# A cross-attention and top-2 expert kernel: the last mixes on TensorE, and a new order in front of the expert steps

## The chip, the cores and the metric

The kernel runs on one core of one Trainium2 chip. The metric is the device time of one execution in microseconds. PE is TensorE, DVE VectorE, ACT ScalarE, POOL GpSimd; SP (SyncE) issues the plain DMAs.

## What is computed

x and ctx are (4, 256, 256) in float32; there are 1024 tokens of 256 values, 16 experts and one shared expert of inner size 352.

```python
x = x + fp8_roundtrip(layernorm(x)) @ fp8_roundtrip(ctx) + mask
t = layernorm(x)
weights, indices = top_k(softmax(t @ gate_w.T), 2)
for e in range(16):
    y += swiglu(t, w1[e], w3[e], w2[e]) * w_e        # inner size 176
out = x + y + swiglu(t, sw1, sw3, sw2)
```

## The kernel before

Four batches b of two 128-token tiles each go through the same stages, and each engine's order is written out by hand as a list of calls. Engines wait for each other through semaphores, so whatever stands behind a waiting instruction on its engine waits too.

**Front.** Per batch: fp8 rounding (round_x, round_ctx), attention on PE, attend and moments on DVE, root on POOL, normalise on ACT, two transposes (turn_t), gate_logits, then choose (DVE: the top 2), prefix (PE: matmuls of 16 to 32 columns that rank the tokens of an expert) and slots (DVE: each token's place in its expert's tile of 128). POOL writes the rows to these places in x_slots, one indirect DMA per tile and choice (place, L308, 16 of them). An expert's first 128 tokens fill tile e; tokens beyond go to spill tiles 16 to 30, by a second pass (spill_slots on DVE, spill on POOL, L320, 14 of them). spill_ready (L658) writes the smaller slot number into the row's own record, once all first-pass rows are placed.

Between these stand the shared expert's matmuls. n is batch times 3 plus a third of its inner size: shared_up(n) on PE (L872, 4 matmuls, 8 records), shared_silu(n) on ACT (L419), shared_mul(n) on DVE (L604); shared_down(b) (L885, 6 matmuls, 12 records) needs three of them, and add_z(b) adds the result to x1 (L609). shared_up(n) needs shared_mul(n-2), since it writes the same PSUM bank.

Expert weights are float32. For experts 0 to 7 the up product uses them as they are ("raw", L990). All other products split a weight into a high part (ACT: up_hi, L377, and down_hi, L382 and L385) and the rest (DVE: up_lo, L590, and down_lo, L596 and L597), as fp32r, and sum three products (L1001, L1028 to L1032). down_hi(e) writes one of six slots of stack_hi, so it waits for down_lo(e-6).

**Expert steps.** step(s) for s = -2 to 31 has tile s+2 transposed, tile s+1 in its up product, tile s in its hidden transpose and tile s-1 in its down product. On PE: tr(s+2) (L979), up(s+1), hT(s) (L1014), down(s-1). On DVE: xT_lo(s+2) (L770, from tile 8 on; up(s+2) needs it), h(s+1) (L779), hT_lo(s) (L782; hT(s+1) needs it), then LO_AT[s] low halves from the list LO_LATER. On ACT: x(s+2) (L481), down_hi(s+14) in steps -2 to 1, silu(s+1) (L488), hT_hi(s) (L493), dup(s+1) (L497), and the copy of y (L503) into one of four slots, which POOL scatters (L326). shared_down(2) stands on PE between step(-2) and step(-1). Spill tiles may use any expert, so up(16) waits for the last up_lo.

**Tail.** The last three shared_up and shared_down(3) follow on PE. SP waits for all scatters and loads the y pairs of the four batches (L257). mix(b) on DVE (L689) multiplies four 128x256 blocks of y rows by their gate weights, one after the other, and adds them to x1; SP stores the result.

In the trace hidden values (h, silu) carry the name q_ctx, whose memory they reuse, and x1 is x.

The lists that the change touches:

```python
HI_UPS = tuple(range(E))
LO_AT = {-1: 1, **{s: 2 - s % 2 for s in range(RAW)}, **{s: 1 for s in range(RAW, E - 1)}}
LO_LATER = tuple((part, e) for e in range(RAW + 2, E) for part in ("up", "down")) + tuple(("up", e) for e in range(RAW))
```

## Time and profile before

| what | value |
|---|---|
| median of 3 timed runs | 157.44 us (157.23 to 157.49) |
| the profiled execution, whole | 156.51 us |
| its span, first to last instruction | 154.8 us |
| PE busy | 119.8 us (77%) |
| DVE busy | 111.9 us (72%) |
| ACT busy | 95.0 us (61%) |
| POOL busy | 86.1 us (56%) |
| mean granted clock of PE | 0.968 |

The span is 1.7 us shorter than the execution's own time. Busy shares are averages over stages with different limits. The seams between stages say more: the front ends, and the steps begin, at about 70 us; the last expert matmul is at 137 us; what follows is the tail.

### The profile page before, as it was taken

To read this page: it belongs to the slowest core of one execution; us is meant where nothing else is said; L and a number is where in the kernel's file an instruction comes from. 1 tells how busy PE (TensorE), PEld (TensorE's weight loads), DVE (VectorE), ACT (ScalarE), POOL (GpSimd) and SP (SyncE) were. 2 spreads that over 40 slices of the span, in tenths; PEclk is the share of its full clock that TensorE was granted. 3 is DMA by queue.
4 is the path that set the end of the run, shared out by engine and by line. 5 is a ranking of instruction groups with operands and counts; after the bars stand their busy time and mean duration, and the time that the engine had idled before them with its cause. 6 is when DMAs were issued, how large, how long until landed. Compare 5 with 4: busy or idle time off the path is not lost.

```text
span 154.8 us, 2762 instructions
## 1 busy us (share of the span) xinstructions
PE 119.8 (77%) x737; PEld 101.0 (65%) x737; DVE 111.9 (72%) x319; ACT 95.0 (61%) x261; POOL 86.1 (56%) x119
## 2 busy tenths in 40 slices
PE   0266024996995899889999999988999999887710
PEld 0124012874884678666687899978999999875500
DVE  1977899869956949967898899994656555413694
ACT  3343972961758769787875667774667776665000
POOL 6799604208367776287757778885455555561000
PEclk9999999999998579999999999999999999999996
DMA  5899999999999992452134347443433210002963
GB/s 176 271 386 387 319 331 320 254 404 397 403 395 397 403 349 84 132 62 56 48 91 128 103 135 168 137 114 105 121 91 76 79 48 5 0 0 67 373 244 132
DMA packets 21359, 30.14 MB, mean 195 GB/s; under 512 B 7288, under 2 KB 15676, under 8 KB 21216
## 3 DMA queue, kind: packets, MB, share of 16 engines
q1 hardware_dynamic: 17328, 24.68, 47.3%
q0 software_dynamic: 4016, 5.29, 12.5%
q8 instruction: 6, 0.10, 0.3%
q14 instruction: 9, 0.07, 0.1%
HBM read 20.43 MB, written 13.33 MB: 218 GB/s over the span
## 4 chain that ended last, share of the span: by engine, by line
PE 52%; DVE 23%; issue 7%; POOL 6%; DMA 5%; ACT 4%; DVEq 0%; POOLq 0%; SPq 0%; ACTq 0%
PE bank L1001 14%; PE bank L872 8%; PE bank L990 4%; PE bank L1014 4%; PE bank L979 4%; DVE x L689 4%; PE bank L885 4%; DVE r L560 2%; DMA lo_raw<-y_pairs 2%; PE bank L1032 2%; PE bank L1028 2%; PE bank L1031 2%; PE bank L1029 2%; PE bank L1030 2%; PE bank L857 2%
## 5 line engine op out<-in xcount | busy, mean ns | idle before, releaser
L326 POOL DMA_INDIRECT y_pairs<-mx,ints x31 | 35.0, 1128 | 21.7 <-ACT mx L503 12.5
L872 PE MATMUL bank<-r,sw 128*128 128x256 f32 (+1 forms) x96 | 26.8, 433 | 2.7 <-DVE h_plain L604 2.7
L1001 PE MATMUL bank<-w_hi,xT 128*128 (+1 forms) x92 | 24.0, 342 | 1.1 <-DVE w_lo L590 1.1
L872 PEld LDWEIGHTS bank<-r,sw 128*128 128x128 f32 (+1 forms) x96 | 19.3, 209 | 7.7 <-DVE h_plain L604 3.9
L308 POOL DMA_INDIRECT x_slots<-r x16 | 16.3, 1020 | 9.7 <-issue 5.0
L488 ACT ACTIVATE q_ctx<-bank 128x176 f32<-128x176 f32 x31 | 9.8, 317 | 15.3 <-PE bank L1001 12.4
L320 POOL DMA_INDIRECT x_slots<-r,ints x14 | 14.7, 1047 | 7.0 <-issue 3.7
L779 DVE TENSOR_TENSOR q_ctx<-q_ctx,bank 128x176 f32<-128x176 f32 x31 | 10.4, 337 | 10.4 <-ACT q_ctx L488 9.7
L392 ACT ACTIVATE r<-x,small 128x256 f32<-128x256 f32 x16 | 8.7, 593 | 14.3 <-POOL small L300 14.3
L1001 PEld LDWEIGHTS bank<-w_hi,xT 128*128 128x128 f32 x92 | 14.9, 189 | 1.5 <-issue 1.3
L1001 PE MATMUL bank<-w_lo,xT 128*128 (+1 forms) x46 | 14.8, 322 | 0.0
L590 DVE TENSOR_TENSOR w_lo<-lo_raw,w_hi 128x704 fp32r<-128x704 f32 x16 | 14.1, 884 | 0.0
L782 DVE TENSOR_TENSOR hT<-bank,hT 128x256 fp32r<-128x256 f32 x31 | 13.2, 425 | 1.0 <-ACT hT L493 1.0
L770 DVE TENSOR_TENSOR xT<-bank,xT 128x256 fp32r<-128x256 f32 x23 | 9.7, 421 | 5.8 <-ACT xT L481 5.8
L1014 PE MATMUL bank<-ident,q_ctx 128*128 128x128 f32 x62 | 12.1, 275 | 0.7 <-DVE hT L782 0.7
L885 PE MATMUL bank<-sw,h_plain 128*128 128x256 f32 (+1 forms) x48 | 11.2, 382 | 1.7 <-issue 1.0
L493 ACT ACTIVATE hT<-bank 128x256 fp32r<-128x256 f32 x31 | 11.9, 384 | 0.4 <-PE bank L1014 0.4
L503 ACT ACTIVATE mx<-bank 128x256 f32<-128x256 f32 x31 | 11.4, 367 | 1.1 <-PE bank L1032 1.1
L979 PE MATMUL bank<-ident,xg 128*128 128x128 f32 x62 | 11.8, 272 | 0.0
L1028 PE MATMUL bank<-w_hi,hT 128*128 128x256 f32 (+1 forms) x31 | 11.3, 365 | 0.4 <-DVE hT L782 0.4
L377 ACT ACTIVATE w_hi<-lo_raw 128x704 fp32r<-128x704 f32 x16 | 11.6, 778 | 0.0
L885 PEld LDWEIGHTS bank<-sw,h_plain 128*128 128x128 f32 (+1 forms) x48 | 8.9, 190 | 3.5 <-issue 1.4
(139 smaller groups left out, 306.6 us busy)
## 6 DMA issues: line engine op xcount, KB each, us to landing
lo_raw<-weights_dram SPq DMA_DIRECT2D x16, 480.0 KB, 11.9
x_slots<-lo_raw SPq DMA_DIRECT2D x1, 4144.0 KB, 23.3
xg<-x_slots SPq DMA_DIRECT2D x31, 128.0 KB
...
```

The source lines that it names most:

```text
L308: pool.indirect_dma_start(x_slots, bass.IndirectOffsetOnAxis(ap=pos[:, i, k:k + 1], axis=0), r1[:, i, :], None, bounds_check=MAXT * P - 1, ...
L320: pool.indirect_dma_start(x_slots, bass.IndirectOffsetOnAxis(ap=spill_i[:, q:q + 1], axis=0), r1[:, i, :], None, bounds_check=MAXT * P - 1 ...
L326: pool.indirect_dma_start(y_dram, bass.IndirectOffsetOnAxis(ap=dest_of[:, j:j + 1], axis=0), yo[:, j % YSLOT, :], None, bounds_check=TOPK ...
L493: a.activation(hT_hi[:, s % 2, :], hT_ps[:, 0:D], ACT.Copy).then_inc(hT_hi_made, 1)
L590: v.tensor_tensor(w_lo[:, c], lo_raw[:, c], w_hi[:, up_cols(e, WROW)].bitcast(F32), ALU.subtract).then_inc(lo_up_made, 1)
L782: v.tensor_tensor(hT_lo[:, s % 2, :], hT_ps[:, 0:D], hT_hi[:, s % 2, :].bitcast(F32), ALU.subtract).then_inc(hT_split, 1)
L872: last = mm(up_ps[n % 2][0:m, part * S:(part + 1) * S], sw[:, w0:w0 + m], xT_all[:, b, c, :], start=(c == 0), stop=(c == DC - 1))
L885: last = mm(z_ps[:, h * D:(h + 1) * D], h_plain[0:m, sh_slot(SHK * b + k), h * P:(h + 1) * P], sw[0:m, w0:w0 + D], start=(k == 0), stop=(k ...
L979: last = tr(xT_ps[n % 2][:, c * P:(c + 1) * P], xg[:, n % XSLOT, c * P:(c + 1) * P], ident[:, :])
L1001: last = mm(to, half[:, n % 2, c * P:(c + 1) * P], wt[:, bass.ds(e * row + c * UP, UP)], start=(q == 0), stop=(q == 3 * DC - 1))
L1014: last = tr(hT_ps[:, c * P:(c + 1) * P], hbuf[:, s % 2, c * P:(c + 1) * P], ident[:, :])
L1028: mm(o, hT_hi[:, n % 2, 0:P], w_hi[:, bass.ds(e * WROW + d0, D)], start=True, stop=False)
```

## The change

The mixes of batches 2 and 3 go from DVE to PE. ACT makes, for each of their four tiles and two choices, a diagonal matrix of the gate weights (row_diag). PE multiplies the y rows by it into PSUM (mix_rows): for batch 3 on top of shared_down(3)'s sums, for batch 2 in a bank of its own. DVE adds the result to x1 (add_rows, add_last). mix(0) and mix(1) stay on DVE. The smaller slot numbers of the second pass go to first_of, and POOL copies them into the records. The orders of all four engines in front of the steps are new; three low halves and five high up halves move into the steps.

```diff
-HI_UPS = tuple(range(E))
-LO_AT = {-1: 1, **{s: 2 - s % 2 for s in range(RAW)}, **{s: 1 for s in range(RAW, E - 1)}}
-LO_LATER = tuple((part, e) for e in range(RAW + 2, E) for part in ("up", "down")) + tuple(("up", e) for e in range(RAW))
+HI_UPS = (0, 1, 2, 3, *range(RAW, E), 4, 5, 6, 7)
+LO_AT = {-1: 1, **{s: 2 for s in range(RAW)}, **{s: 1 for s in range(RAW, E - 2)}}
+LO_LATER = (("down", RAW), *((part, e) for e in range(RAW + 1, E) for part in ("up", "down")), *(("up", e) for e in range(RAW)))
...
+            root(B + 2)
             place(0, 1)
-            root(B + 2)
             place(1, 0)
+            place(1, 1)
+            pool.wait_ge(slots_made, 2)
+            place(2, 0)
             root(B + 3)
-            place(1, 1)
-            for b in range(1, B):
+            place(2, 1)
+            place(3, 0)
+            place(3, 1)
+            for b in range(2, B):
                 place_batch(b)
             pool.wait_ge(spill_made, 1)
             for b in range(B):
                 pool.wait_ge(x_placed[b], 16 * 2 * TOPK)
+            link(g.tensor_copy(pos[:, 1:NT, 0], first_of))
             for q in range(TOPK * (NT - 1) - 4):
                 spill(q)
...
+            def row_diag(b):
+                for i in (2 * b, 2 * b + 1):
+                    for k in range(TOPK):
+                        last = a.activation(w_diag[:, i - 4, k, :], ident[:, :], ACT.Copy, scale=weight[:, i, k:k + 1])
+                last.then_inc(diag_made, 1)
...
+            shared_silu(1)
             normalise(B + 2)
-            shared_silu(1)
             shared_silu(2)
             keep_xT(4)
             keep_xT(5)
             down_hi(2)
+            shared_silu(3)
             normalise(B + 3)
             down_hi(3)
-            shared_silu(3)
             keep_xT(6)
             keep_xT(7)
             down_hi(4, 5)
-            up_hi(0, 1)
+            up_hi(0)
+            shared_silu(4)
             act.wait_ge(chosen_made, B)
             a.activation(logits, logits_ps, ACT.Copy).then_inc(logits_kept, 1)
             down_hi(6, 7)
-            up_hi(2, 3)
-            shared_silu(4)
-            up_hi(4, 5, 6)
             shared_silu(5)
-            up_hi(7, 8, 9)
+            up_hi(1, 2, 3)
             shared_silu(6)
+            up_hi(8, 9)
             down_hi(8, 9, 10)
+            shared_silu(7)
             up_hi(10)
-            shared_silu(7)
             down_hi(11)
-            up_hi(11)
             shared_silu(8)
-            up_hi(12, 13, 14, 15)
+            up_hi(11, 12, 13, 14)
...
+                if s in (2, 3, 4, 5, 6):
+                    up_hi((15, 4, 5, 6, 7)[s - 2])
...
+            act.wait_ge(weights_made, 1)
+            shared_silu(LAST_BATCH + 2)
+            row_diag(2)
+            row_diag(3)
...
+                v.tensor_tensor(first_of, pos[:, rest, 0], spill_i.rearrange("p (i k) -> p i k", k=TOPK)[:, :, 0], ALU.min) \
+                    .then_inc(spill_made, 1)
...
+            def add_rows(b):
+                dve.wait_ge(rows_mixed, b - 1)
+                dve.wait_ge(z_added, b + 1)
+                xb = x1[:, 2 * b:2 * b + 2, :].rearrange("p h d -> p (h d)")
+                v.tensor_tensor(xb, xb, rows_ps[b][:, :], ALU.add).then_inc(mixed, 2)
+
+            def add_last(h):
+                dve.wait_ge(rows_mixed, B - 2 + h)
+                xi = x1[:, NT - 2 + h, :]
+                v.tensor_tensor(xi, xi, last_ps[h][:, h * D:(h + 1) * D], ALU.add).then_inc(mixed, 1)
...
+            round_ctx(3)
             slots(0)
-            round_ctx(3)
+            shared_mul(0)
             attend(2)
             attended_moments(2)
-            shared_mul(0)
+            choose(1)
             round_x(3)
-            choose(1)
             shared_mul(1)
+            slots(1)
             attend(3)
             attended_moments(3)
             shared_mul(2)
-            slots(1)
             choose(2)
             slots(2)
             shared_mul(3)
-            down_lo(0)
+            down_lo(0, 1)
             add_z(0)
+            down_lo(2)
             choose(3)
-            down_lo(1)
+            down_lo(3)
             slots(3)
-            down_lo(2, 3, 4)
             shared_mul(4)
-            down_lo(5)
+            down_lo(4)
             shared_mul(5)
-            down_lo(6)
+            down_lo(5, 6)
             overflow_tiles()
             spill_slots()
+            shared_mul(6)
             add_z(1)
-            spill_ready()
             down_lo(7)
-            shared_mul(6)
+            link(v.memset(hbuf, 0.0))
+            shared_mul(7)
             up_lo(8)
-            shared_mul(7)
-            down_lo(8)
             shared_mul(8)
-            link(v.memset(hbuf, 0.0))
-            up_lo(9)
+            tile_experts()
             add_z(2)
-            down_lo(9)
-            tile_experts()
...
-            mix(2)
-            add_z(B - 1)
-            mix(B - 1)
+            add_rows(2)
+            add_last(0)
+            add_last(1)
...
+            def mix_rows(b, h, to, first):
+                for k in range(TOPK):
+                    last = mm(to[:, h * D:(h + 1) * D], w_diag[:, 2 * b + h - 4, k, :], y_buf[:, b, h, k, :],
+                              start=(first and k == 0), stop=(k == TOPK - 1))
+                return last
...
-                        last = mm(z_ps[:, h * D:(h + 1) * D], h_plain[0:m, sh_slot(SHK * b + k), h * P:(h + 1) * P],
-                                  sw[0:m, w0:w0 + D], start=(k == 0), stop=(k == SHK - 1))
+                        last = mm((z_ps if b < B - 1 else last_ps[h])[:, h * D:(h + 1) * D], h_plain[0:m, sh_slot(SHK * b + k), h * P:(h + 1) * P],
+                                  sw[0:m, w0:w0 + D], start=(k == 0), stop=(k == SHK - 1 and b < B - 1))
...
+            prefix(1)
             attention(3)
             turn_t(4)
             turn_t(5)
-            prefix(1)
             gate_logits(4)
             gate_logits(5)
             shared_up(3)
+            prefix(2)
             shared_down(0)
             turn_t(6)
             turn_t(7)
-            prefix(2)
             gate_logits(6)
             gate_logits(7)
+            shared_up(4)
             prefix(3)
-            shared_up(4)
             shared_up(5)
...
+                pe.wait_ge(diag_made, b - 1)
+                pe.wait_ge(y_loaded[b], 16)
+                mix_rows(b, 0, rows_ps[b], True)
+                mix_rows(b, 1, rows_ps[b], True).then_inc(rows_mixed, 1)
+            pe.wait_ge(diag_made, B - 2)
+            pe.wait_ge(y_loaded[B - 1], 16)
+            for h in range(2):
+                mix_rows(B - 1, h, last_ps[h], False).then_inc(rows_mixed, 1)
```

Three places in the orders. On PE, around prefix(3), ahead of shared_up(4); before:

```order
L857 MATMUL bank<-gate,r 128x16 [waits chosen_made,xT_made]
L857 MATMUL bank<-gate,r 128x16
L857 MATMUL bank<-gate,r 128x16 [waits chosen_made,xT_made]
L857 MATMUL bank<-gate,r 128x16
L896 MATMUL bank<-first_bf,ones_bf 128x32 [waits ranks_read,chosen_made]
L898 MATMUL bank<-picked,lower 128x32
L900 MATMUL bank<-picked,ones_bf 128x32 x6
L898 MATMUL bank<-picked,lower 128x32
L900 MATMUL bank<-picked,ones_bf 128x32 x6
L902 MATMUL bank<-picked,ones_bf 128x16 x2
L872 MATMUL bank<-r,sw 128x256 [waits sh_made]
L872 MATMUL bank<-r,sw 128x256 x3
```

and with the change:

```order
L882 MATMUL bank<-gate,r 128x16 [waits chosen_made,xT_made]
L882 MATMUL bank<-gate,r 128x16
L882 MATMUL bank<-gate,r 128x16 [waits chosen_made,xT_made]
L882 MATMUL bank<-gate,r 128x16
L897 MATMUL bank<-r,sw 128x256 [waits sh_made]
L897 MATMUL bank<-r,sw 128x256 x3
L927 MATMUL bank<-first_bf,ones_bf 128x32 [waits ranks_read,chosen_made]
L929 MATMUL bank<-picked,lower 128x32
L931 MATMUL bank<-picked,ones_bf 128x32 x6
L929 MATMUL bank<-picked,lower 128x32
L931 MATMUL bank<-picked,ones_bf 128x32 x6
L933 MATMUL bank<-picked,ones_bf 128x16 x2
```

The four matmuls of shared_up(4) now stand ahead of the prefix matmuls, which wait for choose(3).

On DVE, from add_z(2) to step 0, before:

```order
L609 TENSOR_TENSOR x<-x,bank 128x512 [waits sd_done]
L596 TENSOR_TENSOR w_lo<-lo_raw,w_hi 128x256 [waits hi_down_made]
L597 TENSOR_TENSOR w_hi<-hi_raw,stack_hi 128x256
L666 TENSOR_TENSOR tables<-wide,halves 1x240
L668 TENSOR_REDUCE wide<-tables 1x15 [waits dve_link]
L669 TENSOR_SCALAR ex_row<-wide 1x15 [waits dve_link]
L779 TENSOR_TENSOR q_ctx<-q_ctx,bank 128x176 [waits silu_made]
L590 TENSOR_TENSOR w_lo<-lo_raw,w_hi 128x704 [waits hi_up_made]
L779 TENSOR_TENSOR q_ctx<-q_ctx,bank 128x176 [waits silu_made]
L782 TENSOR_TENSOR hT<-bank,hT 128x256 [waits hT_hi_made]
L596 TENSOR_TENSOR w_lo<-lo_raw,w_hi 128x256 [waits hi_down_made]
L597 TENSOR_TENSOR w_hi<-hi_raw,stack_hi 128x256
```

and with the change:

```order
L682 TENSOR_TENSOR tables<-wide,halves 1x240
L684 TENSOR_REDUCE wide<-tables 1x15 [waits dve_link]
L685 TENSOR_SCALAR ex_row<-wide 1x15 [waits dve_link]
L630 TENSOR_TENSOR x<-x,bank 128x512 [waits sd_done]
L804 TENSOR_TENSOR q_ctx<-q_ctx,bank 128x176 [waits silu_made]
L617 TENSOR_TENSOR w_lo<-lo_raw,w_hi 128x256 [waits hi_down_made]
L618 TENSOR_TENSOR w_hi<-hi_raw,stack_hi 128x256
L804 TENSOR_TENSOR q_ctx<-q_ctx,bank 128x176 [waits silu_made]
L807 TENSOR_TENSOR hT<-bank,hT 128x256 [waits hT_hi_made]
L611 TENSOR_TENSOR w_lo<-lo_raw,w_hi 128x704 [waits hi_up_made]
L617 TENSOR_TENSOR w_lo<-lo_raw,w_hi 128x256 [waits hi_down_made]
L618 TENSOR_TENSOR w_hi<-hi_raw,stack_hi 128x256
```

add_z(2) now follows tile_experts; down_lo(8) stands in step -1 (the first pair of a row that writes w_lo 128x256 and one that writes w_hi), and up_lo(9) and down_lo(9) in step 0 behind hT_lo(0), where up_lo(9) and down_lo(9) used to be done before the steps.

On ACT, steps 1 and 2, before:

```order
L481 ACTIVATE x_plain<-bank 128x256 [waits up_done,tile_in_psum]
L382 ACTIVATE w_hi<-lo_raw 128x256 [waits w_loaded15]
L385 ACTIVATE stack_hi<-hi_raw,small 128x256 [waits lo_down_made]
L488 ACTIVATE q_ctx<-bank 128x176 [waits h_made,up_done]
L493 ACTIVATE hT<-bank 128x256 [waits hT_in_psum]
L497 ACTIVATE q_ctx<-q_ctx 128x48 [waits h_made]
L503 ACTIVATE mx<-bank 128x256 [waits y_done]
L481 ACTIVATE x_plain<-bank 128x256 [waits up_done,tile_in_psum]
L488 ACTIVATE q_ctx<-bank 128x176 [waits h_made,up_done]
L493 ACTIVATE hT<-bank 128x256 [waits y_done,hT_in_psum]
```

and with the change:

```order
L496 ACTIVATE x_plain<-bank 128x256 [waits up_done,tile_in_psum]
L393 ACTIVATE w_hi<-lo_raw 128x256 [waits w_loaded15]
L396 ACTIVATE stack_hi<-hi_raw,small 128x256 [waits lo_down_made]
L505 ACTIVATE q_ctx<-bank 128x176 [waits h_made,up_done]
L510 ACTIVATE hT<-bank 128x256 [waits hT_in_psum]
L514 ACTIVATE q_ctx<-q_ctx 128x48 [waits h_made]
L520 ACTIVATE mx<-bank 128x256 [waits y_done]
L496 ACTIVATE x_plain<-bank 128x256 [waits up_done,tile_in_psum]
L388 ACTIVATE w_hi<-lo_raw 128x704 [waits w_loaded15]
L505 ACTIVATE q_ctx<-bank 128x176 [waits h_made,up_done]
L510 ACTIVATE hT<-bank 128x256 [waits y_done,hT_in_psum]
```

down_hi(15) waits, in the third row of each, for down_lo(9); up_hi(15), a copy of 128x704, now stands in step 2 ahead of silu(3).

## Rows read from the trace of the kernel before

**Rows 1.** Timeline, PE, front: start us, us, engine, line, operation, tiles, count [idle before, releaser].

```profile
37.99 1.97 PE L872 MATMUL bank<-r,sw 128*96 128x256 f32 x8 [1.31 <-DVE h_plain L604]
...
51.00 0.20 PE L896 MATMUL bank<-first_bf,ones_bf 1*128 1x32 bf16 x1 [2.58 <-DVE picked L623]
...
51.59 5.98 PE L872 MATMUL bank<-r,sw 128*128 128x256 f32 x16
```

**Rows 2.** Windows: us, busy of PE, PEld, DVE, ACT, POOL, then clock, DMA share, GB/s.

```profile
49.50:51.00 1.50, 0.00 (x0) 0.00 (x1) 1.43 (x9) 0.77 (x3) 0.97 (x1) 0.50 1.03 403
56.00:57.00 1.00, 1.00 (x6) 0.79 (x5) 0.91 (x3) 1.00 (x2) 0.69 (x2) 0.89 0.99 378
```

**Rows 3.** Timeline, entry into the expert steps and step 4.

```profile
66.93 2.81 ACT L377 ACTIVATE w_hi<-lo_raw 128x704 fp32r<-128x704 f32 x4
...
67.53 2.86 PE L885 MATMUL bank<-sw,h_plain 128*128 128x256 f32 x12 [0.70 <-DVE h_plain L604]
...
70.45 1.35 PE L990 MATMUL bank<-lo_raw,x_plain 128*128 128x352 f32 x4
...
80.61 0.38 PE L979 MATMUL bank<-ident,xg 128*128 128x128 f32 x2
```

**Rows 4.** Timeline of step 2, DVE and ACT.

```profile
78.13 0.34 DVE L779 TENSOR_TENSOR q_ctx<-q_ctx,bank 128x176 f32<-128x176 f32 x1
...
79.56 0.42 DVE L596 TENSOR_TENSOR w_lo<-lo_raw,w_hi 128x256 fp32r<-128x256 f32 x1
...
80.00 0.32 ACT L488 ACTIVATE q_ctx<-bank 128x176 f32<-128x176 f32 x1 [0.70 <-PE bank L990]
...
80.34 0.34 DVE L779 TENSOR_TENSOR q_ctx<-q_ctx,bank 128x176 f32<-128x176 f32 x1
```

**Rows 5.** Timeline, PE's first matmul of an fp32r step: tiles 8, 9, 14, 15, 16.

```profile
87.38 0.57 PE L1001 MATMUL bank<-w_hi,xT 128*128 128x352 f32 x2
...
89.56 0.59 PE L1001 MATMUL bank<-w_hi,xT 128*128 128x352 f32 x2
...
99.55 0.57 PE L1001 MATMUL bank<-w_hi,xT 128*128 128x352 f32 x2
...
101.54 0.57 PE L1001 MATMUL bank<-w_hi,xT 128*128 128x352 f32 x2
...
104.89 0.58 PE L1001 MATMUL bank<-w_hi,xT 128*128 x2 [1.11 <-DVE w_lo L590]
```

**Rows 6.** The tail: timeline rows, one window, then L257, L385 and y landing.

```profile
144.73 2.83 PE L885 MATMUL bank<-sw,h_plain 128*128 128x256 f32 x12 [0.96 <-issue]
...
144.81 5.21 DVE L689 SCALAR_TENSOR_TENSOR x<-lo_raw,small,x 128x256 f32<-128x256 f32 x12 [0.18 <-DMA lo_raw<-y_pairs]
...
149.94 0.68 DVE L609 TENSOR_TENSOR x<-x,bank 128x512 f32<-128x512 f32 x1
...
150.72 1.80 DVE L689 SCALAR_TENSOR_TENSOR x<-lo_raw,small,x 128x256 f32<-128x256 f32 x4
...
143.00:144.00 1.00, 0.77 (x4) 0.28 (x2) 0.00 (x0) 0.20 (x1) 0.00 (x0) 1.00 1.01 365
...
L257 SPq DMA_DIRECT2D lo_raw<-y_pairs x4: 319/429/432, 141.3 to 142.6; - x4
...
DMA to landing us min/median/max: 3.4/5.0/6.4
...
L385 ACT ACTIVATE stack_hi<-hi_raw,small x16: 491/500/508, 34.2 to 75.6; 128x256 fp32r<-128x256 f32 x16
```

**Rows 7.** Timeline of the front, POOL, DVE and SP's queue.

```profile
42.88 0.21 POOL L298 TENSOR_SCALAR small<-small 128x2 f32<-128x2 f32 x1 [2.29 <-DVE small L533]
...
59.11 0.26 DVE L639 TENSOR_TENSOR tables<-bank,wide 128x112 f32<-128x112 f32 x1
...
60.35 0.97 POOL L308 DMA_INDIRECT x_slots<-r  x1 [0.30 <-issue]
...
62.79 0.33 SPq L252 DMA_DIRECT2D xg<-x_slots  x1
```

More of the change, by code:

```diff
@@ L150, in build @@
         spill_i = ints[:, 32:32 + TOPK * (NT - 1)]
+        first_of = ints[:, 48:48 + NT - 1]
         dest_of = ints[:, 64:64 + MAXT]
@@ L508, in _ @@
             a.activation(soft, soft, ACT.Exp).then_inc(exp_made, 1)
-            for n in range(LAST_BATCH, SHK * B):
-                shared_silu(n)
+            shared_silu(LAST_BATCH)
+            shared_silu(LAST_BATCH + 1)
+            act.wait_ge(weights_made, 1)
+            shared_silu(LAST_BATCH + 2)
+            row_diag(2)
+            row_diag(3)
         @block.vector
@@ L656, in spill_slots @@
                 link(v.tensor_reduce(spill_i.rearrange("p (i k) -> p i k", k=TOPK), pair_t[:, rest, :, :], AX.X, ALU.add))
-            def spill_ready():
-                for b in range(B):
-                    dve.wait_ge(x_placed[b], 16 * 2 * TOPK)
-                rest = slice(1, NT)
-                v.tensor_tensor(pos[:, rest, 0], pos[:, rest, 0], spill_i.rearrange("p (i k) -> p i k", k=TOPK)[:, :, 0],
-                                ALU.min).then_inc(spill_made, 1)
+                v.tensor_tensor(first_of, pos[:, rest, 0], spill_i.rearrange("p (i k) -> p i k", k=TOPK)[:, :, 0], ALU.min) \
+                    .then_inc(spill_made, 1)
             def tile_experts():
@@ L1042, in _ @@
             shared_down(B - 1)
+            for b in range(2, B - 1):
+                pe.wait_ge(diag_made, b - 1)
[6 more added lines that the diff above has]
+                mix_rows(B - 1, h, last_ps[h], False).then_inc(rows_mixed, 1)
 def kernel(**inputs):
```

8 lines of the change are left out of this document (7 added, 1 removed).

## The prediction

> **What bounds the kernel now.** I read the page's busy shares and chain first, then windows over the stages, then the timeline of each seam. PE is the busiest engine and leads the chain, so a gain counts only if PE starts its expert steps earlier, runs them closer together, or the tail after its last matmul shortens. There are four places.
>
> (a) Front. In front of the steps PE does shared-expert matmuls in order with small ones that DVE feeds. It stood 1.31 us before shared_up(2), which waited for DVE's shared_mul(0), and 2.58 us before prefix(3), which waited for choose(3) [rows 1]. In the second gap the granted clock fell to its lower level (0.50, which is 1.2 GHz of 2.4) and was back only at 56 us [rows 2]. So shared_up(4) and (5), 16 records, took 5.98 us; at the pace of the 8-record row (1.97) they take 3.9.
>
> (b) Entry. shared_down(2) starts at 67.53, ACT copies four up halves from 66.93 to 69.7, up(0) starts at 70.45, and tr(6), the transpose of tile 6 in step 4, at 80.61 [rows 3].
>
> (c) Loop. A raw step (experts 0 to 7) lasts 2.21 us from h to h. DVE needs nearly all of it when it also makes two low halves: h, hT_lo and an up half take 78.13 to 79.56, and the pair of a down half comes on top, until 80.23 or so [rows 4]. ACT stands 0.70 us idle in it before its silu. An fp32r step lasts 1.99, but up(16) came 3.35 after up(15), since it needs the last up_lo and stood 1.11 us idle for it [rows 5].
>
> (d) Tail. DVE mixes all four batches and adds z, from 144.81 to 152.52, while PE is done at 147.56 [rows 6].
>
> **Front, worked out.** shared_mul(0) moves ahead of attend(2), so shared_up(2) follows shared_up(1) with no gap (-1.3). But attention(3) still needs round_x(3), which ends at 39.7 by DVE's new order as by the old, so PE starts shared_up(3) at 42.0 as before: this gain is spent in one gap. Now prefix(2) stands before shared_down(0). It waits 0.4 for choose(2), which ends at 44.15, and takes 0.45; shared_down(0) starts at 44.65 instead of 43.8, the two turns at 47.25, the gate matmuls behind ACT's copies at 48.2. They end at 49.1, and shared_up(4) follows at once, with prefix(3) behind it. The 2.58 gap is filled. With starts 1.81 apart for an 8-record group at the high clock and 2.60 for shared_down, PE goes: shared_up(4) 49.1, prefix(3) 51.0, shared_up(5) 51.5, count 53.3, shared_up(6) 53.7, shared_down(1) 55.5, shared_up(7) 58.1. shared_up(8) needs shared_mul(6), which DVE now has behind overflow and spill slots. That chain takes 3.7 us (from 59.11 to the free DVE at 62.8 [rows 7]). It starts at 55.7, since shared_mul(5) ends at 54.3 and down_lo(5,6) take 1.35: it ends at 59.4, so shared_up(8) starts at 60.0 and ends at 61.9. After it DVE's add_z, down_lo(7), memset, shared_mul(7), up_lo(8), shared_mul(8) end at 63.2.
>
> What is late next: the x slots. POOL's 16 placings are 1.28 apart with norm work (root) between, and POOL stood 2.29 us for root(B+3) with placings behind it [rows 7]. Now two more placings run in that wait, slots(1) and slots(2) being made earlier; what else is behind root is unmoved: the last placing starts at 58.7 instead of 60.35, and SP issues tile 0's load 2.44 later [rows 7], at 61.1, with 2.3 to land by my estimate (from below 0, from above 3.4, the fastest of the larger y loads [rows 6]). So tile 0 is there at 63.4, behind DVE's 63.2, and shared_down(2) starts at 63.7, against 67.53: **-3.8** (bounds -4.3 and -2.7 by the landing; -1.8 if the clock doesn't stay up). The copy of first_of costs POOL one small operation, 0.2 to 0.7 (its operations of the root chain on 128x2 are of that size, 0.21 for the first [rows 7]), ahead of the spills, which start about 2 us earlier all the same; scatter(4) then lands 0.7 before ACT needs its y slot, the ten spills and then scatters and spills in turn laid out 1.3 apart. It costs nothing; without that cover up to 1 us.
>
> Then up(0) starts at 66.6, 3.85 earlier, and as DVE has neither down_lo(9) nor tile_experts between add_z(2) and h(0), which held h(0) by 0.5, step 2 would begin 4.4 earlier. Two waits take some back. down_hi(15) in step 1 may write its ring slot of stack_hi only after down_lo(9), which was done before the steps and is now DVE's last piece of step 0, behind up_lo(9). ACT reaches it at 71.35, DVE ends it at 72.35: silu(2) is 1.0 late behind it, h(2) and hT_lo(1) with it, and PE stands 0.7 before hT(2) and 0.3 before hT(3). At tr(6), 80.61 before [rows 3], the lead is **3.5**.
>
> **Loop.** Steps 2 to 6 put one up_hi each on ACT. It fits the 0.70 idle (0.71 each when in a row [rows 3]), so ACT's cycle becomes 2.15 to 2.2 against 2.21: no cost, but no lateness is made up either. DVE now has a pair of halves in each of steps 0 to 7 (16 plus one, where it had 13 up to step 7). Its cycle of 2.10 is hidden up to step 5. In step 6 xT_lo(8) comes on top, and DVE, which before had a pair only in every other step and got ahead in between, is not ahead. xT_lo(8) lands at 84.35, and PE wants it at 83.75: +0.65. xT_lo(9), behind up_lo(15) and down_lo(15), costs +0.55, and xT_lo(10), behind two up halves (2.6 us of DVE in a 1.99 step), +0.55. Before, only the second of these cost something, 0.2 (up(9) started 2.18 after up(8), where 1.99 is the period [rows 5]); the sum is **+1.5**. The bounds: 0 if DVE keeps its slack, and +3 if each pair costs its busy time without overlap (2.49 for 2.21 in eight steps, and 0.7 in step 7). I take the middle, since the trace shows DVE's queue running at the overlapped pace.
>
> In exchange the last up_lo is made in step 13, not 14. up(16) needs no wait, 3.35 becomes 1.99: **-1.36** [rows 5]. The bounds are 0 and 1.36; nothing else it waits for comes within 0.9 of it.
>
> **Tail.** DVE keeps mix(0) and mix(1), 8 of the 12 instructions that took 5.21, to 148.3. PE goes on after shared_down(3) at 147.56 with 8 float32 matmuls of 128x256, two records each; 12 records took 2.83, 0.223 from start to start: 8 x 0.445 = 3.56, to 151.1 [rows 6]. Batch 2's result is there at 149.4; batch 3 begins at 149.35, and its y load, the last of four, landed 6.4 after its issue at 142.6, at 149.0 [rows 6]. add_rows(2) (0.68, as L609) is hidden; add_last(1), 128x256 out of PSUM, costs 0.34 to 0.68 by its neighbours (128x176 and 128x512), 0.45 taken: DVE ends at 151.65 instead of 152.52: **-0.85**. ACT's 8 diagonals are bounded above by 0.50 each (128x256 with a pointer scale [rows 6]): from 144.2, 146.2 for batch 2 and 148.2 for batch 3, both ahead of PE, so no cost. Bounds of the tail -1.3 and +0.4 (if the diagonals or y loads hold PE by a microsecond).
>
> **Sum.** -3.5 + 1.5 - 1.36 - 0.85 = -4.2. The profiled execution took 156.51 us, so 152.3; the median of the timed runs is 157.44, 0.93 above it, and I forecast **153.2** there.
>
> **Rivals.**
> 1. The loop costs nothing (20%): ACT's wait for down_lo(9) and DVE's pairs are hidden, if DVE runs more than the 0.1 a step ahead that [rows 4] leave it. -3.9 - 1.36 - 0.85 = -6.1: 151.3.
> 2. The clock still falls in the front (14%). Against it: no long gap is left between 42 and 62, and a gap of 1.31 left the clock up [rows 1, 2]. For it: PE went idle at 48.42 and the clock was down by 49.5, behind a stretch of small matmuls, and the change puts four gaps of 0.2 to 1.0 and such matmuls there. It costs the 2.04 again: 155.3.
> 3. The clock falls for the tail (4%), the one on the other side. PE runs there in bursts between waits for DVE. At 1.2 GHz shared_down(3) and the mixes, 14 matmuls, take 0.445 more each, 6.2 in all, where before only the 6 of shared_down lay there and DVE's mixes hid them: 157.44 - 4.2 + 6.2 = 159.4, slower. It decides from the tenth matmul at the low clock on. Against it: with PE busy 0.77 us in 143 to 144, between two waits, the clock stayed at 1.00 [rows 6]. The Trainium skill (TensorE: Matmul & The Clock Gate, Part 1) says that the gate halves the array's clock when PE has been idle, and gives it back only after sustained work. By that rule moving DVE's work to an engine that has just waited is a risk here; the tail's window so far speaks against it.
> 4. The front doesn't do what it says (12%): the x slots or ACT hold PE until 66, so that only 1.5 of the 3.5 is left: 155.2.
>
> **How the numbers follow.** Forecast 50%, rivals 20, 14, 4 and 12%. The range 150.9 to 155.6 holds the forecast with about 1.5 either way (the bounds of loop and tail), rival 1 and most of 2 and 4. Within 0.2% (0.3 us, about what a measurement of this kernel can tell) needs rival 2 or 4 with a loop cost at its bound: 3%. Slower: rival 3 and the worst corners: 5%. Faster: 92%.
>
> **What the profile will show.** shared_down(2) near 63.7; clock 1.00 through 48 to 57; shared_up(4) and (5) at 1.97 each; up(0) near 66.6; ACT idle before the stack copy of step 1, and PE waits before hT(2), up(8), up(9), up(10) of 0.5 to 0.7; none before up(16); DVE's last add at 0.45 after PE's last matmul. Wrong would be a clock at 0.50 anywhere between the front and 147, waits of PE for xg beyond 1 us, or a loop that costs more than 3.

## The result, and the profile of the changed kernel

The changed kernel takes 154.75 us as the median of four runs (154.57 to 155.65), beside 157.38 (157.23 to 157.49) for the kernel before on the same chip: ratio 0.9845, 95% interval 0.9821 to 0.9869, or 2.4 us less by that ratio and 2.6 between the medians. Medians hold every execution; the ratios leave out those that lie more than 1.5% above the fastest of their kernel. The profiled execution took 154.84, against 156.51 of the one profiled before. The forecast was 153.2: side and range held, and the gain between the medians is 1.6 us short of the point.

Where it went, from marks that both traces have (us; minus is earlier than before):

| mark | before | changed | shift | forecast |
|---|---|---|---|---|
| shared_down(2) | 67.53 | 65.13 | -2.40 | -3.8 |
| tr(6), step 4 | 80.61 | 78.49 | -2.12 | -3.5 |
| up(10) | 91.58 | 90.52 | -1.06 | -2.0 |
| up(16) | 104.89 | 102.49 | -2.40 | -3.4 |
| y loads issued | 141.34 | 138.93 | -2.41 | -3.4 |
| end of DVE's last instruction | 152.52 | 150.94 | -1.58 | -4.2 |

The front first, PE's timeline in the changed kernel (columns as in rows 1):

```profile
49.42 1.97 PE L897 MATMUL bank<-r,sw 128*128 128x256 f32 x8
51.33 0.18 PE L927 MATMUL bank<-first_bf,ones_bf 1*128 1x32 bf16 x1
...
64.85 0.44 PE L1010 MATMUL bank<-ident,xg 128*128 128x128 f32 x2 [2.78 <-DMA xg<-x_slots]
65.13 2.76 PE L916 MATMUL bank<-sw,h_plain 128*128 128x256 f32 x12
67.72 0.39 PE L1010 MATMUL bank<-ident,xg 128*128 128x128 f32 x2
67.94 1.35 PE L1021 MATMUL bank<-lo_raw,x_plain 128*128 128x352 f32 x4
```

And windows of the same trace (columns as in rows 2; the last three numbers are clock, DMA share and GB/s):

```profile
49.50:51.00 1.50, 1.50 (x8) 1.34 (x8) 1.32 (x9) 1.30 (x3) 1.09 (x2) 1.00 1.04 398
56.00:57.00 1.00, 1.00 (x7) 0.87 (x6) 0.90 (x5) 1.00 (x3) 0.69 (x2) 1.00 1.02 390
62.00:65.00 3.00, 0.22 (x2) 0.15 (x2) 2.29 (x6) 3.00 (x6) 1.29 (x2) 1.00 0.44 112
```

The stretch that [rows 1, 2] showed at 0.50, with 16 records in 5.98 us, now runs at 1.00, eight records in 1.97. The gap of 2.58 before prefix(3) is gone. In its place stands one of 2.78 before tile 0's transposes: PE waits for xg, the load of the x slots.

POOL and SP's queue, which [rows 7] showed for before:

```profile
35.86 1.17 POOL L313 DMA_INDIRECT x_slots<-r  x1 [5.20 <-DVE r L656]
37.74 0.22 POOL L303 TENSOR_SCALAR small<-small 128x2 f32<-128x2 f32 x1 [0.72 <-DVE small L554]
...
39.66 1.47 POOL L313 DMA_INDIRECT x_slots<-r  x1 [0.17 <-issue]
...
60.33 0.97 POOL L313 DMA_INDIRECT x_slots<-r  x1 [0.30 <-issue]
...
62.76 1.75 SPq L257 DMA_DIRECT2D xg<-x_slots  x4
```

The last of the sixteen placings starts at 60.33, as before (60.35). SP follows 2.43 later, and the tile is there after 2.1. That is the whole chain of the 2.78.

Steps 1 and 6 to 14, one row of ACT, then PE:

```profile
73.71 0.51 ACT L396 ACTIVATE stack_hi<-hi_raw,small 128x256 fp32r<-128x256 f32 x1 [1.01 <-DVE w_hi L618]
```

```profile
75.30 0.41 PE L1045 MATMUL bank<-ident,q_ctx 128*128 128x128 f32 x2 [0.53 <-DVE hT L807]
...
78.49 0.38 PE L1010 MATMUL bank<-ident,xg 128*128 128x128 f32 x2
...
85.62 0.59 PE L1032 MATMUL bank<-w_hi,xT 128*128 128x352 f32 x2
...
88.00 0.59 PE L1032 MATMUL bank<-w_hi,xT 128*128 128x352 f32 x2
...
90.52 0.59 PE L1032 MATMUL bank<-w_hi,xT 128*128 128x352 f32 x2 [0.26 <-DVE xT L795]
...
100.50 0.57 PE L1032 MATMUL bank<-w_hi,xT 128*128 128x352 f32 x2
...
102.49 0.57 PE L1032 MATMUL bank<-w_hi,xT 128*128 x2
```

ACT waits 1.01 for down_lo(9), up(8) to up(10) come 2.38 and 2.52 apart instead of 1.99, and up(16) follows up(15) by 1.99 where [rows 5] have 3.35.

The tail, timeline of PE and then DVE, and the landing of the y loads (for before, [rows 6]):

```profile
142.31 2.83 PE L916 MATMUL bank<-sw,h_plain 128*128 128x256 f32 x12 [1.01 <-issue]
146.79 3.69 PE L903 MATMUL bank<-lo_raw,hi_raw 128*128 128x256 f32 x16 [1.65 <-DMA lo_raw<-y_pairs]
```

```profile
148.85 0.69 DVE L703 TENSOR_TENSOR x<-x,bank 128x512 f32<-128x512 f32 x1 [3.15 <-issue]
149.66 0.42 DVE L708 TENSOR_TENSOR x<-x,bank 128x256 f32<-128x256 f32 x1
150.52 0.42 DVE L708 TENSOR_TENSOR x<-x,bank 128x256 f32<-128x256 f32 x1 [0.44 <-PE bank L903]
```

```profile
L262 SPq DMA_DIRECT2D lo_raw<-y_pairs x4: 320/429/432, 138.9 to 140.2; - x4
...
DMA to landing us min/median/max: 3.2/5.5/7.7
```

The sixteen records of the mixes take the 3.6 that was worked out, but begin 1.65 after shared_down(3), for want of batch 2's y load. The tail, from the issue of the y loads to the end of DVE, is 12.01 us long here and was 11.18.

### The profile page after: what moved, and what is told of

The parts are those of the page before. It is cut to its first block, busy times and chain, and to the rows that moved or that the text cites. A ratio compares the mean times of both kernels' runs of the same rounds, so it can differ in the third digit from the quotient of the medians.

```text
span 153.1 us, 2794 instructions
## 1 busy us (share of the span) xinstructions
PE 123.0 (80%) x753; PEld 102.7 (67%) x753; DVE 108.9 (71%) x313; ACT 97.6 (64%) x269; POOL 88.1 (58%) x120
## 4 chain that ended last, share of the span: by engine, by line
PE 37%; DVE 22%; POOL 14%; issue 11%; DMA 11%; ACT 3%; SPq 1%; POOLq 0%; DVEq 0%; ACTq 0%
PE bank L1032 13%; POOL x_slots L313 7%; DMA lo_raw<-y_pairs 5%; DVE w_lo L611 4%; PE bank L1010 3%; PE bank L1045 3%; PE bank L903 2%; PE bank L897 2%; DVE r L581 2%; POOL small L304 2%; DVE q_ctx L804 2%; DMA x<-x_dram 2%; PE bank L916 2%; DVE w_lo L617 2%; DMA x_slots<-r 2%
## 5 line engine op out<-in xcount | busy, mean ns | idle before, releaser
L331 POOL DMA_INDIRECT y_pairs<-mx,ints x31 | 35.7, 1152 | 19.4 <-ACT mx L520 11.3
L897 PE MATMUL bank<-r,sw 128*128 128x256 f32 (+1 forms) x96 | 24.5, 407 | 0.8 <-DVE h_plain L625 0.8
L313 POOL DMA_INDIRECT x_slots<-r x16 | 17.1, 1068 | 9.9 <-DVE r L656 5.5
L897 PEld LDWEIGHTS bank<-r,sw 128*128 128x128 f32 (+1 forms) x96 | 17.8, 193 | 4.4 <-DVE h_plain L625 1.2
L514 ACT ACTIVATE q_ctx<-q_ctx 128x48 f32<-128x48 f32 x31 | 7.5, 243 | 6.1 <-DVE q_ctx L804 2.9
```

The source lines that it names most:

```text
L313: pool.indirect_dma_start(x_slots, bass.IndirectOffsetOnAxis(ap=pos[:, i, k:k + 1], axis=0), r1[:, i, :], None, bounds_check=MAXT * P - 1, ...
L331: pool.indirect_dma_start(y_dram, bass.IndirectOffsetOnAxis(ap=dest_of[:, j:j + 1], axis=0), yo[:, j % YSLOT, :], None, bounds_check=TOPK ...
L897: last = mm(up_ps[n % 2][0:m, part * S:(part + 1) * S], sw[:, w0:w0 + m], xT_all[:, b, c, :], start=(c == 0), stop=(c == DC - 1))
```

## The experiments

Times are medians with the range of the runs; each ratio is to the kernel before on the same chip, with its 95% interval. The kernel before took 157.2 us beside experiments 1 to 4, 156.94 beside 5 to 8 and 157.43 beside 9 to 12.

**1 and 2. The tail alone, and the front alone.** tail_only is the kernel before with PE's mixes of batches 2 and 3; front_only is the changed kernel with those mixes back on DVE. Of tail_only's edit, the calls on ACT and DVE (mix_rows and its calls on PE are as in the change):

```diff
+            act.wait_ge(weights_made, 1)
+            shared_silu(LAST_BATCH + 2)
+            row_diag(2)
+            row_diag(3)
...
-            mix(2)
-            add_z(B - 1)
-            mix(B - 1)
+            add_rows(2)
+            add_last(0)
+            add_last(1)
```

> The kernel before with the change's tail alone: batches 2 and 3 mixed on PE, front and loop untouched. The prediction's theory: -0.85 against the kernel before, about 156.5, with PE going from shared_down(3) to the mixes without a wait. The rival that the changed kernel's profile suggests: the y load of batch 2 lands 7.7 us after the first of the four is issued, PE waits 1.7 for it, and the tail is 0.8 longer than with all mixes on DVE, about 158.2. Between them: the wait of 1.7 is chance of one execution and the gain is 0 to 0.5.

> The change without its tail: all four mixes on DVE again, front and loop as changed. If the tail gives its -0.85, this is 0.85 slower than the changed kernel, about 155.6; if the tail costs 0.8 as the one profile reads, it is 0.8 faster, about 154.0; if the tail is worth nothing, 154.75. In each case the first y load is issued near 138.9, as in the changed kernel, 2.4 earlier than before.

tail_only: 157.3 us (155.99 to 158.2), ratio 0.9999 (0.9966 to 1.0032). front_only: 155.87 (155.67 to 156.59), 0.991 (0.9884 to 0.9936). By itself the move of the mixes is worth nothing that ten runs show. They are two groups, five at a mean clock of 0.978 (157.34 to 158.2) and five at 0.987 to 0.989 (155.99 to 157.27), where the kernel before has 0.967 to 0.977 beside them; in the profiled one, of the second group, shared_up(4) and (5) took 5.39 instead of 5.98. So the tie holds a part of the front's clock, which the runs don't take apart from the tail. PE's timeline in tail_only:

```profile
144.92 2.83 PE L918 MATMUL bank<-sw,h_plain 128*128 128x256 f32 x12 [1.02 <-issue]
148.38 3.69 PE L905 MATMUL bank<-lo_raw,hi_raw 128*128 128x256 f32 x16 [0.63 <-DMA lo_raw<-y_pairs]
```

It waits 0.63 for batch 2 and ends DVE's last add 10.98 us after the issue of the loads, against 11.18 in before. front_only has the surprise of the case:

```profile
64.47 0.44 PE L977 MATMUL bank<-ident,xg 128*128 128x128 f32 x2 [2.73 <-DMA xg<-x_slots]
64.74 4.44 PE L883 MATMUL bank<-sw,h_plain 128*128 128x256 f32 x12
```

```profile
65.00:66.00 1.00, 1.00 (x5) 0.86 (x4) 0.00 (x0) 1.00 (x3) 0.87 (x1) 0.70 0.95 141
66.00:68.00 2.00, 2.00 (x7) 1.55 (x6) 0.00 (x0) 0.03 (x1) 1.52 (x2) 0.50 0.68 72
```

The same twelve matmuls that took 2.76 in the changed kernel's profile take 4.44, at the lower clock (0.50, 1.2 GHz), right behind the same wait for tile 0. So the wait can cost 1.7 us beyond its own length.

**3. Placings earlier by their order.** slots(0) ahead of round_ctx(3) on DVE, and place(0, 1) ahead of root(6) on POOL:

```diff
+            slots(0)
             round_ctx(3)
-            slots(0)
...
             place(0, 0)
+            place(0, 1)
             root(B + 2)
-            place(0, 1)
```

> The changed kernel with slots(0) ahead of round_ctx(3) on DVE and place(0,1) ahead of root(B+2) on POOL, as before the change. Theory: POOL's 16 placings pace tile 0. The first starts at 35.0 instead of 35.9 and one more fits ahead of root, so the last starts 1.2 earlier than 60.3, PE's wait of 2.8 for tile 0 shrinks by 1.2, and the time falls to about 153.5. Rival: the later root(B+2) delays batch 2 and what waits behind it, PE's shared-expert chain comes later by as much, and the time stays at 154.7.

154.3 us (153.53 to 155.57), ratio 0.9816 (0.9749 to 0.9882). The last placing was hardly earlier in the profile, 60.06, since POOL stood 1.03 for slots(3) in front of the last four. round_ctx(3), now behind slots(0), made PE stand 1.18 before attention(3)'s matmuls and 0.46 for a table at 39.4; the clock read 0.50 from 44 to 46, and shared_up(3) took 3.66 instead of 1.97. PE's wait for tile 0 shrank to 0.29, but because PE came later (shared_up(7) at 60.73 instead of 58.45), not the tile. So the run says little of the slots themselves.

**4. No wait for the placings.** The first four tiles loaded from x instead of the slots, so that it leaves the wait and the gathered rows of these tiles out:

```diff
-            for b in range(B):
-                sp.wait_ge(x_placed[b], 16 * 2 * TOPK)
             for j in range(MAXT):
+                if j == XSLOT:
+                    for b in range(B):
+                        sp.wait_ge(x_placed[b], 16 * 2 * TOPK)
...
-                sp.dma_start(xg[:, j % XSLOT, :], slot_rows[:, j, 0:D])
+                sp.dma_start(xg[:, j % XSLOT, :], x_rows[0][:, 0:D] if j < XSLOT else slot_rows[:, j, 0:D])
```

> The changed kernel with tiles 0 to 3 loaded from x itself and not from the slots (so these tiles compute on other rows), which frees tile 0 from the placings; the later tiles wait for them as before. Theory: DVE's shared_mul(8) is next, shared_down(2) starts at 63.2 instead of 65.1, and all of the 1.9 is kept to the end: about 152.8. Rival: DVE, which is idle 3.6 before add_z(2) in the changed kernel, and the low halves in the steps take it back, and less than 0.6 is kept: about 154.2.

152.67 us (152.32 to 152.87), ratio 0.9707 (0.9679 to 0.9735), 2.1 us under the changed kernel. shared_down(2) starts at 63.19, behind DVE (idle 1.20), and the clock was 1.00 in it. So the wait for the x slots is the 1.4 us that the front is short of its forecast, and more than that in time.

**5. The changed kernel again.**

> The changed kernel as it is, a second time, beside its variants. If its executions all do the same, 154.75 us and a profile with shared_down(2) at 65.1 at the full clock and PE standing 1.65 us for the y load of batch 2. If the clock falls in some executions in the 2.8 us that PE stands for tile 0 (the front with the DVE mixes showed that, 4.44 us for shared_down(2) instead of 2.76), a profile or some times lie 1.5 us above the fastest.

154.93 us (153.66 to 155.47), ratio 0.9837 (0.9794 to 0.988). Its executions, and those of the other kernels, list the mean clock:

| kernel | mean clock of each execution | PE's wait before tile 0 or shared_down(2), profiled | clock behind it, profiled |
|---|---|---|---|
| changed, first runs and these | 1.00 in 4 (153.66 to 154.84 us), 0.988 or 0.989 in 6 (154.57 to 155.65) | 2.78 and 2.68 | 1.00 and 0.50 |
| y_order, stores_later, halves_early (below) | 1.00 in 5, 0.987 to 0.989 in 13 | 2.67, 2.85, 2.77 | 0.50, 1.00, 0.50 |
| front_only | 0.973 to 0.976 in 4 | 2.73 | 0.50 |
| pool_swap (below) | 0.989 in 6 | 2.01 | 0.50 |
| x_elsewhere | 1.00 in 4 | 1.20 | 1.00 |
| down_first (below) | 1.00 in 6 | 1.41 | 1.00 |
| best (below) | 1.00 in 5 | 1.41 | 1.00 |

(front_only's mean also holds some 4 us at the end of the kernel, where PE has nothing left to do and a low clock costs nothing.) In the profile of these runs shared_down(2) took 4.00, at this clock:

```profile
64.00:65.00 1.00, 0.92 (x4) 0.83 (x5) 0.00 (x0) 0.73 (x2) 0.69 (x2) 0.50 0.92 232
65.00:67.00 2.00, 2.00 (x6) 1.64 (x5) 0.00 (x0) 0.89 (x3) 1.51 (x2) 0.50 0.95 78
```

In six of ten executions the mean clock was that of a fall, and the execution in the section on the result was one of the other four. The medians of the two groups are 155.0 and 154.2. The Trainium skill (TensorE: Matmul & The Clock Gate, Part 1) says that the array's clock is halved by default and that activity releases it; the rows above agree as to the two levels.

**6. y loads in another order,** 0, 2, 1, 3, so that PE's first batch is second:

```diff
-            for b in range(B):
+            for b in (0, 2, 1, 3):
                 sp.dma_start(y_buf
```

> The changed kernel with the y loads issued in the order of batches 0, 2, 1, 3. Theory A, the gain of the tail is lost to the landing of the y loads, which come one after the other (1.65 us of PE standing before batch 2's mixes): batch 2, now second, is there when shared_down(3) ends, PE's mixes start at once, the last add ends 1.6 to 1.9 earlier: 153.0. DVE waits some 1 us more for batch 1, still ahead of PE's end. Rival B, the tail lost its 0.85 elsewhere (mixes too slow, adds): 154.75 as before.

154.36 us (153.53 to 155.26), ratio 0.9812 (0.9777 to 0.9847), not apart from the changed kernel beside it. Batch 2 was there in time, but batch 3 was not (PE's timeline):

```profile
146.21 1.97 PE L903 MATMUL bank<-lo_raw,hi_raw 128*128 128x256 f32 x8
148.92 1.97 PE L903 MATMUL bank<-lo_raw,hi_raw 128*128 128x256 f32 x8 [0.75 <-DMA lo_raw<-y_pairs]
```

The wait moved from one load to the next, and 1.8 us of mixes follow the last landing whichever engine makes them. Theory A named the resource and overstated the gain.

**7. Out stores behind the y loads.**

```diff
+            sp.wait_ge(y_loaded[B - 1], 16)
             for b in range(B - 1):
                 sp.wait_ge(mixed, 2 * b + 2)
```

> The changed kernel with the first three out stores held back until the last y load has landed. Theory C, the store of batch 0 (256 KB, issued at 144.0) takes DMA time from the y loads of batches 2 and 3: without it batch 2 lands up to 0.7 us earlier and the time is 154.1 to 154.4. Theory A without C (the loads are bound by their own 2 MB and issue): 154.75, unchanged, or 0.2 more since the stores now run later, beside the last adds.

155.33 us (153.77 to 156.52), ratio 0.987 (0.9824 to 0.9916): no gain. The loads landed 3.8/6.0/7.2 after their issue (3.2/5.5/7.7 in the changed kernel), so nothing shows the stores beside them to hold the last one; one profile against a landing that varies can't rule out some tenths.

**8. DVE's load in the raw loop.** Three low halves made while DVE stood 3.57 us before add_z(2):

```diff
             tile_experts()
+            down_lo(8)
+            up_lo(9)
+            down_lo(9)
             add_z(2)
...
-LO_AT = {-1: 1, **{s: 2 for s in range(RAW)}, **{s: 1 for s in range(RAW, E - 2)}}
-LO_LATER = (("down", RAW), *((part, e) for e in range(RAW + 1, E) for part in ("up", "down")), *(("up", e) for e in range(RAW)))
+LO_AT = {-1: 1, **{s: 2 for s in range(RAW - 3)}, **{s: 1 for s in range(RAW - 3, E - 2)}}
+LO_LATER = (*((part, e) for e in range(RAW + 2, E) for part in ("up", "down")), *(("up", e) for e in range(RAW)))
```

> The changed kernel with DVE's down_lo(8), up_lo(9) and down_lo(9) made in the 3.6 us that DVE stands before add_z(2), so that three steps of the raw loop have one low half instead of two. Theory: the wait of ACT for down_lo(9) (1.01) and the late xT_lo(8) to (10) are DVE's load in the loop and go: hT(2) without its 0.53, up(8) to up(10) on their period: 1.3 to 1.6 us less, 153.3. Rival, the loop is bound by ACT (an up half in each of steps 2 to 6): only the 0.5 of hT(2) goes, 154.3.

154.24 us (152.56 to 155.49), ratio 0.9779 (0.9736 to 0.9822). PE's timeline of up(8) to up(12), and the row of ACT ahead of the last:

```profile
85.32 0.57 PE L1035 MATMUL bank<-w_hi,xT 128*128 128x352 f32 x2
...
87.31 0.57 PE L1035 MATMUL bank<-w_hi,xT 128*128 128x352 f32 x2
...
89.30 0.57 PE L1035 MATMUL bank<-w_hi,xT 128*128 128x352 f32 x2
...
94.63 0.59 PE L1035 MATMUL bank<-w_hi,xT 128*128 128x352 f32 x2 [1.10 <-DVE xT L798]
```

```profile
93.46 0.38 ACT L520 ACTIVATE mx<-bank 128x256 f32<-128x256 f32 x1 [1.96 <-DMA y_pairs<-mx,ints]
```

The theory of the loop holds: the waits of step 1 are gone (up(0) to tr(6) 9.69 against 10.54 in the profile of experiment 5), and up(8), (9), (10) are 1.99 apart. up(0) to up(10) is 2.1 shorter. Two steps on, 1.35 of it is given back: ACT waits 1.96 for a y slot, which POOL's scatter has to empty, and POOL has run its spills and scatters back to back since 62.

**9. The changed kernel with shared_down(2) first.** It needs DVE's shared_mul(8) and no tile:

```diff
-            step(-2)
             shared_down(2)
+            step(-2)
```

> The changed kernel with shared_down(2) ahead of tile 0's transposes on PE: it needs shared_mul(8) (done at 63.4) and no tile. Theory (the wait of 2.7 to 2.8 us for tile 0 costs its own time, and in most executions also the clock, which falls in it): PE stands 1.5 instead of 2.7, shared_down(2) starts at 63.5, the clock stays up in all executions (mean 1.00 where it was 0.989 in four of six), up(0) starts at 67.0 where it was 67.9 at the full clock and 68.6 to 68.9 after a fall. Of that up to 0.5 is given back at up(12), since POOL's spills and scatters, which run without a gap from 62 to 93, give ACT its y slots not before 93: 153.2 us, where the changed kernel has 153.7 at the full clock and 154.93 as median. Rival, the clock falls for another reason (small matmuls, the transposes): the mean stays at 0.989 in most executions and the median at 154.5 or above.

152.66 us (151.7 to 152.93), ratio 0.9697 (0.9668 to 0.9726), level with experiment 4, which leaves the wait out altogether, and 2.3 under the changed kernel for two exchanged lines. PE's timeline and two windows:

```profile
62.75 2.86 PE L916 MATMUL bank<-sw,h_plain 128*128 128x256 f32 x12 [1.41 <-DVE h_plain L625]
65.45 0.60 PE L1010 MATMUL bank<-ident,xg 128*128 128x128 f32 x4
66.30 1.16 PE L1021 MATMUL bank<-lo_raw,x_plain 128*128 128x352 f32 x3 [0.26 <-ACT x_plain L496]
```

```profile
62.00:65.00 3.00, 2.25 (x10) 2.00 (x11) 1.55 (x5) 2.47 (x4) 1.79 (x3) 1.00 0.52 135
65.00:68.00 3.00, 2.75 (x14) 1.92 (x13) 0.69 (x1) 2.13 (x7) 2.39 (x3) 1.00 0.81 133
```

The tile lands behind the twelve matmuls and nobody waits for it. up(0) starts at 66.30, 0.3 ahead of what the prediction had, tr(6) at 76.97. The clock was 1.00 in five executions and 0.998 in one. In the profile y was issued at 137.46 and DVE ended at 147.93, a tail of 10.47: this time the y loads landed after 3.5/4.9/6.1, and PE's mixes didn't wait.

**10. The gap filled in the kernel before,** and nothing else:

```diff
-            prefix(3)
             shared_up(4)
+            prefix(3)
```

> The kernel before with one exchange alone: shared_up(4) ahead of prefix(3) on PE, so that the 2.58 us of standing are filled. Theory (the front lost 2 us to the clock and some to the gap, and the x slots allow only part of it back): the clock of 49 to 57 stays at 1.00, the mean of the execution goes from 0.968-0.977 to 0.985 or above, shared_down(2) starts at 65.2 to 66.0 instead of 67.53: 155.2 to 155.8, 1.3 to 1.8 less than before. Rival (the gap only moves: DVE's queue or prefix(3) holds the later steps): less than 0.5.

156.87 us (155.83 to 158.49), ratio 0.9959 (0.993 to 0.9988): 0.6 us less where the theory wanted 1.3 to 1.8 and the rival less than 0.5, so nearer the rival. The interval of 0.2 to 1.1 holds the rival and leaves the theory out. The profile is of the longest execution and is read only for where things stand. DVE:

```profile
63.37 0.17 DVE L662 TENSOR_TENSOR r<-r,ints 128x7 int32<-128x7 int32 x1 [0.60 <-DMA x_slots<-r]
```

and PE:

```profile
55.62 1.99 PE L872 MATMUL bank<-r,sw 128*128 128x256 f32 x8 [1.17 <-DVE h_plain L604]
...
60.39 1.89 PE L872 MATMUL bank<-r,sw 128*128 128x256 f32 x8
...
64.59 2.02 PE L872 MATMUL bank<-r,sw 128*96 128x256 f32 x4 [2.32 <-DVE h_plain L604]
```

The clock is 1.00 from 48 to 57, as the theory has it. But a new wait of 2.32 stands before shared_up(8): DVE's overflow and spill chain, with its own wait of 0.60 for the placings in spill_ready, stands ahead of shared_mul(6). (In this execution the clock also fell behind it, to 0.58 from 64 to 67; seven of the twelve have a mean clock of 0.988 to 0.993, so it isn't the rule.) That the gain of the front needs the other parts of the change, DVE's new order and POOL's copy of first_of, which takes DVE's wait for the placings away, is read from these orders; no run adds them one by one.

**11. POOL's second placing ahead of root(6),** the POOL half of experiment 3.

> The changed kernel with POOL's second placing ahead of root(6), as before had it, and nothing else moved. Theory (the number of POOL's operations in front of the last placing paces the x slots; the placing that ran behind root(6) left 3.8 us between the first two): the second placing runs at 37.1, all others up to 1 us earlier, the last at 59.3 to 59.6, PE waits 1.8 to 2.0 for tile 0 instead of 2.7, and if that is too short for the clock to fall, 153.0 to 153.5. Rival: root(6) runs 0.5 later, and with it the norm, the turns and all of PE's front: PE stands longer in it (the variant with slots(0) early lost the clock after standing 1.18 us in front of attention(3)), 154.5 or above.

154.97 us (153.15 to 155.85), ratio 0.9798 (0.9752 to 0.9844): no gain over the changed kernel that the intervals show. Placings at 35.65, 37.12 and 40.35, the last at 58.88 (59.66 in experiment 5), and PE's wait is 2.01, as the theory has it. But tile 0 was there only 0.17 earlier (63.91 against 64.08), and the other 0.50 of the shorter wait is PE coming later (shared_up(7) at 58.28 instead of 57.79), which is the rival's half. And the clock fell all the same (0.989 in all six, shared_down(2) 4.44 long), and up(0) came at 68.69, where a wait of 2.68 gave 68.62.

**12. All of 6, 8, 9 and 11 in one kernel.**

> All that the runs point to in one kernel: shared_down(2) ahead of the transposes, POOL's second placing ahead of root(6), DVE's three low halves in front of the steps, y loads in the order 0, 2, 1, 3. If the gains add: front 153.2 as down_first, loop 0.8 less (halves_early ran up(0) to up(12) in 25.8 instead of 26.6, the rest bounded by POOL's spills and scatters, which start up to 1 us earlier here: up to 1.5), tail 0.5 less: 151.0 to 152.0 at the full clock. Rival: POOL's chain bounds the loop whatever is done before it, 152.5 to 153.

153.31 us (152.38 to 153.75), ratio 0.9753 (0.9724 to 0.9782): slower than experiment 9 alone, in the place that the rival named. The front was 0.6 later (shared_down(2) at 63.34, root(6) being behind a placing), and PE stood 1.35 before up(9) and 0.60 before up(12), with ACT waiting 1.87 and 1.26 for y slots. What DVE's loop gains here, POOL's spills and scatters take back.

## Why the prediction was right in side and short in size

**Gap and clock in the front: as forecast.** shared_up(4), prefix(3), shared_up(5), shared_down(1) and shared_up(7) start 0.3 to 0.4 behind the times worked out (49.42, 51.33, 51.86, 55.86, 58.45), the clock stays at 1.00, and DVE is done at 63.43 against 63.2.

**The x slots: the first of two steps that failed.** "The last placing starts at 58.7" counted two placings into POOL's wait for root(7). But the change also put the second placing behind root(6), where POOL stood idle 0.72 before root(6) and the placing came at 39.66 instead of 36.43, its place in the trace of before. POOL then had no wait left for root(7) to fill: root(7) itself began at 44.97, 2.1 later than before, with the placings behind it. What one move won the other lost: 60.33, so tile 0 at 64.85 instead of 63.4, and -2.4 instead of -3.8 at shared_down(2). That is the mechanism of rival 4 at some two thirds of its price (1.4 of 2.0). The prediction had named a wait of PE for xg beyond 1 us as a sign of being wrong; it was 2.78, and the prediction's own times (shared_up(8) done at 61.9, tile 0 there at 63.4) already gave 1.5. Experiments 4 and 9 show that it is this wait. In experiment 11 the second placing in its old place brought the last one 0.8 forward, and tile 0 by 0.17 only; why the landing followed so little stays open.

**The clock: rival 2 at another place.** The gap that the change closed was not the only place for a fall. In six of ten executions the clock fell in the new wait for tile 0 or right behind it (by their mean clock, and by the one of them that was profiled), for 1.2 to 1.7 us of shared_down(2). The prediction gave the fall 14% and named small gaps; the place to ask was the wait of 1.5 for xg that its own times give. With the order of experiment 9 the kernel takes 152.66, 0.5 under the forecast.

**POOL's copy of first_of: free, with less cover than forecast.** The copy runs at 62.85 and the first spill behind it at 63.94 instead of 64.37, 0.4 earlier where some 2 were forecast, and ACT waited no more than 0.27 for a y slot between 80 and 110 in the changed kernel's profile. POOL, before and then changed:

```profile
64.37 0.97 POOL L320 DMA_INDIRECT x_slots<-r,ints  x1 [3.05 <-DVE r L662]
```

```profile
62.85 0.30 POOL L373 COPY r<-ints 128x7 int32<-128x7 int32 x1 [1.55 <-DMA x_slots<-r]
63.94 0.99 POOL L325 DMA_INDIRECT x_slots<-r,ints  x1 [0.78 <-POOL r L373]
```

With a shorter loop it waits 1.96 and 1.87 (experiments 8 and 12), so this cover is thin.

**Step 1: as forecast.** ACT's wait for down_lo(9) is 1.01 (1.0), PE's before hT(2) 0.53 (0.7), the loss up to tr(6) 0.39 (0.35).

**Loop: right mechanism, 0.4 too dear.** up(8), (9), (10) cost 0.36, 0.20 and 0.50 more than before, +1.06 for +1.5; up(10) was rated best, up(8) worst. Experiment 8 shows DVE's pairs to be the cause.

**up(16): exact,** -1.36.

**Tail: the second step that failed, and in the profile the larger one.** The -0.85 was not there. The matmuls (3.69 for 3.56) and adds (0.42 for 0.45) cost what was said, and the diagonals were hidden (0.30 each). What failed is the sentence that takes PE's mixes to begin behind shared_down(3): batch 2's load had no row of its own, and PE stood 1.65 for it. That is the 1.7 between the forecast and the profile. The tail was +0.83 there, 0.2 less than before in tail_only, and 0.7 less in experiment 9, each as the last load landed 7.7, 6.6 or 6.1 after its issue. front_only against the changed kernel would allow the tail up to 1 us; tail_only allows half a microsecond at most. Part of the first is front_only's clock, which fell in all its four executions. The profiles side by side narrow it. With DVE's mixes the tail takes 11.18 and 11.74 at last landings of 6.4 and 7.3 (before, front_only); with PE's it takes 10.54 and 10.98 at 6.2 and 6.6 (experiment 4, tail_only), and 11.56 and 12.01 at 7.2 and 7.7 (experiment 7, the changed kernel). By my estimate from these, with one profile each, PE's mixes gain 0.1 to 0.4 at the same landing. Why the landing varies stays open.

**The sum.** -1.67 between the profiled executions (-4.2 forecast), -2.6 between the medians. The profiled execution of before lay 0.9 under its median, that of the changed kernel at its own: 0.9 of the 2.5 missed in the profile is this choice of execution, and the median misses by 1.6. The two steps that failed make 3.1 together (1.4 for the slots, 1.7 for the tail); that the median missed by only half of it is luck, as the loop was 0.4 cheaper than forecast and the choice of execution gave the rest.
